# First reciprocal deviation moved ahead of the last group's bounding on GpSimd, and seven identity products between the last group's turns

**Profiler page.** The page is one execution under the profiler, slowest core; times in us unless marked ns, Lnnn a source line. Parts: engine busy times, 40 slices in busy tenths (PEclk is TensorE's granted clock), DMA queues, the critical chain, the costliest instruction groups (busy, mean ns, idle before and its releaser), DMA issues.

```text
span 299.2 us, 4133 instructions
## 1 busy us (share of the span) xinstructions
PE 247.5 (83%) x1250; PEld 174.4 (58%) x1250; DVE 218.5 (73%) x579; ACT 156.2 (52%) x396; POOL 165.9 (55%) x213
## 2 busy tenths in 40 slices
PE   0568799899869877779887887699999999998990
PEld 0435565546434447565545765486877877786780
DVE  7587667889734799674578969577677678769894
ACT  4035567466544625851608324455564666566780
POOL 5543168844592332494112372856676586657796
PEclk9997779999997999999999989979999999999998
DMA  6599200000000000000000000000000000000000
GB/s 192 106 283 290 62 4 0 0 2 0 1 0 2 0 0 0 3 0 0 3 0 0 2 0 0 2 0 1 0 2 2 0 0 2 1 0 9 21 18 26
DMA packets 16182, 7.75 MB, mean 26 GB/s; under 512 B 3041, under 2 KB 16033, under 8 KB 16161
## 3 DMA queue, kind: packets, MB, share of 16 engines
q1 hardware_dynamic: 14737, 6.40, 8.6%
q10 hardware_dynamic: 1424, 1.10, 1.2%
HBM read 6.97 MB, written 0.52 MB: 25 GB/s over the span
## 4 chain that ended last, share of the span: by engine, by line
PE 39%; DVE 31%; POOL 13%; ACT 8%; issue 4%; DMA 2%; SPq 1%; POOLq 0%; DVEq 0%; ACTq 0%
PE PS L1164 5%; PE PS L1165 5%; PE PS L1166 5%; PE PS L741 4%; POOL PT L406 4%; POOL ACP L463 3%; PE PS L867 2%; PE PS L853 2%; POOL PO L473 2%; PE PS L820 2%; DMA rows_b<-in_L_xattn_bv 2%; DVE ACD L1621 2%; DVE hmx L1543 2%; DVE mx L1317 2%; ACT YS L707 2%
## 5 line engine op out<-in xcount | busy, mean ns | idle before, releaser
L463 POOL TENSOR_TENSOR ACP<-ACP,YS 128x384 f32<-128x384 f32 x48 | 48.5, 1011 | 17.1 <-ACT YS L707 14.7
L707 ACT ACTIVATE YS<-PS,RW 128x384 f32<-128x384 f32 (+2 forms) x96 | 39.9, 473 | 29.7 <-PE PS L1166 24.6
L1621 DVE SCALAR_TENSOR_TENSOR ACD<-PS,RW,ACD 128x128 f32<-128x128 f32 (+2 forms) x88 | 41.4, 471 | 9.3 <-PE PS L1166 6.8
L1164 PE MATMUL PS<-WEh,XTh 128*128 128x512 f32 x96 | 42.6, 444 | 2.6 <-ACT YS L707 2.0
L406 POOL TENSOR_SCALAR PT<-PT 128x512 f32<-128x512 f32 x40 | 25.2, 630 | 27.9 <-ACT PT L551 26.0
L1166 PE MATMUL PS<-WEh,XTl 128*128 128x512 f32 x96 | 39.0, 406 | 0.0
L1165 PE MATMUL PS<-WEl,XTh 128*128 128x512 f32 x96 | 38.8, 405 | 0.0
L1317 DVE TENSOR_REDUCE mx<-PS 128x4 f32<-128x616 f32 x32 | 24.6, 792 | 10.3 <-PE PS L820 10.1
L551 ACT ACTIVATE PT<-PS 128x512 f32<-128x512 f32 x40 | 22.5, 597 | 10.5 <-PE PS L853 9.8
L1164 PEld LDWEIGHTS PS<-WEh,XTh 128*128 128x128 f32 x96 | 18.9, 197 | 7.1 <-ACT YS L707 2.4
L420 POOL TENSOR_TENSOR WEl<-WE,WEh 128x384 fp32r<-128x384 f32 x16 | 16.7, 1067 | 9.5 <-ACT WEh L576 9.5
(11 more groups left out here) (292 smaller groups left out, 565.2 us busy)
## 6 DMA issues: line engine op xcount, KB each, us to landing
WE<-in_L_ffn_q_proj SPq DMA_DIRECT2D x4, 256.0 KB, 4.8
WE<-in_L_ffn_k_proj SPq DMA_DIRECT2D x4, 256.0 KB, 4.9
WE<-in_L_ffn_v_proj SPq DMA_DIRECT2D x4, 256.0 KB, 5.1
OE<-in_L_ffn_o_proj SPq DMA_DIRECT2D x4, 256.0 KB, 5.0
X<-in_x SPq DMA_DIRECT2D x2, 256.0 KB, 3.2
WL<-in_L_xattn_W_f ACTq DMA_DIRECT2D x1, 512.0 KB, 5.0
out<-X SPq DMA_DIRECT2D x8, 64.0 KB, 1.5
WL<-in_L_xattn_W_f ACTq DMA_DIRECT2D x1, 256.0 KB, 5.1
```

Of the source, the lines that this page charges most:

```text
L463: added = pool.tensor_tensor(acc, first, part(e), ALU.add)
L707: last = act.activation(YS[:, slot, base + off:base + off + z - a], bank(2 + n % RING, z - a, off), ACT.Copy, scale=w[:, t, e:e + 1])
L1164: pe.matmul(bank(k), xh, wh, start=True, stop=False)
L1621: ins = v.scalar_tensor_tensor(acc, src, w, acc, ALU.mult, ALU.add)
```

**Timings so far.**

| | us |
|---|---|
| median of 3 runs | 299.27 (299.0 to 299.77) |
| profiled execution, its own time | 301.38 |
| profiled execution, span | 299.2 |
| TensorE busy | 247.5 (83%) |
| VectorE busy | 218.5 (73%) |
| GpSimd busy | 165.9 (55%) |
| ScalarE busy | 156.2 (52%) |
| mean granted TensorE clock | 0.961 |

**Computes.**

```python
x = x + _L0_xattn_ref(_layernorm(x, axis=-1), ctx_768, ...)   # 16 heads, 154 keys
x = x + _L0_ffn_ref(_layernorm(x, axis=-1), ...)              # down(silu(gate(x)) * up(x))
x = x + _L1_xattn_ref(_layernorm(x, axis=-1), ctx_768, ...)
x = x + _L1_ffn_ref(_layernorm(x, axis=-1), ...)

def _layernorm(x, axis=-1, eps=1e-05):
    m = jnp.mean(x, axis=axis, keepdims=True)
    v = jnp.var(x, axis=axis, keepdims=True)
    return (x - m) / jnp.sqrt(v + eps)
```

**Patch.** On GpSimd `ln_batch(2, 0)` moves from after the third unit of the last step to after the last unit of the step before. On VectorE its statistics move ahead of the conversion of the feed-forward weights. On TensorE `hold_clock` is defined earlier and called three times, for two, three and two products.

```diff
@@ gpsimd
                 if v % NU == NU - 1 and v // NU < NG:
                     spread_keys(1, v // NU)
-                if v == NU * (NI - 1) + 2:
+                if v == NU * (NI - 1) - 1:
                     ln_batch(2, 0)
@@ tensor
+            def hold_clock(k, n):
+
+                for _ in range(n):
+                    pe.matmul(bank(k, R), ident[:, :], ident[:, :], start=True, stop=True)
...
             pv_tail(NI - 1)
             pv_main(NI - 1)
             ffn_step(0, 0)
+            hold_clock(5, 2)
             turn_heads_sum(3)
+            hold_clock(5, 3)
             turn_heads(1)
+            hold_clock(5, 2)
             project(1)
             ffn_step(0, 1)
...
-            def hold_clock(k, n):
-
-                for _ in range(n):
-                    pe.matmul(bank(k, R), ident[:, :], ident[:, :], start=True, stop=True)
@@ vector
+            ln_stats_batch(2, 0)
             ffn_weights()
-            ln_stats_batch(2, 0)
             normalise(2)
```

**Effect.** The edit saved 0.8% of the run time.

| | before | after |
|---|---|---|
| median | 299.77 us (298.78 to 301.67, 17 runs) | 297.82 us (296.03 to 298.63, 17 runs) |
| profiled execution, its own time | 301.38 us | 297.11 us |
| profiled execution, span | 299.2 us | 295.0 us |

The ratio is 0.992, with a 95% interval from 0.9899 to 0.9941: some 1.8 to 3.0 us faster.

A forecast was written before the change was run, and what follows sets the result against it. From 81 to 92 us one chain sets the end: GpSimd's last-group bounding, TensorE's value products, then sums, turns and projection across ScalarE, VectorE and TensorE. 299.3 - 1.0 + 0.1 - 1.3 = 297.1 us, range 295.8 to 299.1.

The forecast's parts named there:

- The deviation's 1.0 us: Before the last group's value products: running the reciprocal deviation while GpSimd waits for exponentials saves 1.0 us, not 1.4.
- The products' cost of 0.1 us: On TensorE ahead of the head turns: two products need 0.5 us where 0.37 us is idle, costing 0.1 us.
- The clock's 1.3 us: At the projection and first gate and up products: a clock that stays up saves 1.3 us; chance about two in three.
- The forecast's way to slower: Clock falls all the same; earlier arrival sets off another half-speed stretch further on, 1.4 us or more: about 300.2 us; slower 0.09.

**Why the prediction had the total and missed the clock.**

Forecast were 297.1 us and 2.2 us gained: 1.0 us by moving the deviation ahead of the last group's bounding (GpSimd's limiting of the exponentials), 1.3 us by a clock that the seven identity products keep up, less 0.1 us for these products. Measured were 297.82 us and a ratio of 0.992 (0.9899 to 0.9941), 1.8 to 3.0 us gained, inside the range of 295.8 to 299.1 us.

The main cause of the gain is the move of the deviation and its statistics, not the products. With the move and no products the kernel ran at a ratio of 0.993 (0.9903 to 0.9956), and again at 0.995 (0.9926 to 0.9974); with the products and no move at 0.9997 (0.9976 to 1.0019). In the traces the move takes 1.55 us (16.67 to 15.12 us) off the way from the first batch's residual sum on VectorE after the attention to the second batch's.

- **The deviation's 1.0 us** held. With the deviation moved on GpSimd alone, without the statistics' new order and without products, that way shrank by 1.08 us (16.67 to 15.59 us). The cap was the one forecast: GpSimd gave up the 1.4 us of the two operations between its boundings, but TensorE turned feed-forward weights first and idled only 0.98 us ahead of the last group's value products, and that idle time is what went.
- **The statistics' order** was given no price of its own, and took 0.47 us off that way (15.59 to 15.12 us). The run times do not show it (297.59 us for the move with the statistics, 297.37 us without); at an equal mean clock they differ by an estimated 0.6 us (standard error 0.3). Before, the conversion of the feed-forward weights (0.75 us on VectorE) overlapped a bounding on GpSimd, which took 1.09 us where the median is 0.61 us, and the value products of the group before the last waited for it. With the statistics first, the conversion falls beside the deviation's small first operation, which then takes 0.61 us where it took 0.19 us, while GpSimd has little else to do. The Trainium skill (SBUF — State Buffer, Who interferes with whom) says that the two engines share a pair of ports, held for a whole instruction by the first to issue, and that VectorE's tensor_scalar can take that pair in its two-port modes. The trace agrees in kind: the bounding begun inside the conversion took 0.47 us longer, in each of the four profiles with the old order. It ended a little sooner than after a wait for the conversion's recorded end, which would have made it 1.23 us.
- **The products' cost of 0.1 us** held: 0.10 us alone (16.67 to 16.77 us), 0.09 us beside the move (15.12 to 15.21 us).
- **The clock's 1.3 us** is the step that failed. It read one profiled execution as the rule: there the granted clock fell to half, 1.2 GHz, from 91.8 to 95.2 us. A second profile of the same kernel has no fall at this place. Of five profiles without the products, of the kernel before and of the move, two have it, of three with them none: too few to say that the products do nothing, but the kernel with the products alone gains at most 0.24% (0.7 us). The size of one fall was about right, 1.40 us; that it is there in every execution, for the products to take away, was wrong.
- **The forecast's way to slower**, that sooner arrival sets off a half-speed stretch further on, is in part what came, though the kernel was not slower for it. (By the forecast's own terms, 298.4 us without the clock's gain and a stretch of 1.4 us, that way gives 299.8 us or more; its 300.2 us takes 1.8 us.) All three profiles that have the move of both deviation and statistics and no fall at 88 to 95 us have one between 128 and 140 us; none of the five others has. It cost 1.24 to 1.66 us on the way from the first batch's sum after the feed-forward to the second attention layer's end (60.5 us without it), about what a fall in the earlier stage costs. These three also reached that sum soonest, at 102.2 to 103.3 us, and the others at 103.4 to 106.6 us. But the latest with a fall and the earliest without are 0.07 us apart, and no run tested that sooner arrival is the cause.

That the total came out near the forecast is luck in part: most of the clock's share did not come, and an unpriced 0.47 us stood in for some of it. The path accounts for 1.45 us; the ratios say 1.8 to 3.0 us in the first comparison of the two kernels and 1.1 to 2.8 us (0.9935, 0.9908 to 0.9962) in a second one. At an equal mean clock the executions of the second one give an estimated 1.68 us (standard error 0.25), which 1.45 us fits; the changed kernel's mean clock was a little higher, 0.967 against 0.965. How much of the rest is clock and how much noise is not settled. Two patterns in the eight profiles of this and the neighbouring kernels show where clock can come in, both in stretches that the change leaves as they were, and no experiment tested either. The three executions that reached the last layer norm's input soonest (before 164.5 us) took 130.7 us from there to the end, the five later ones 132.1 to 132.8 us, with a half-speed stretch between 191 and 198 us that the three lack. And the first batch's sum after the attention came at 74.0 to 75.1 us in the five profiles with the deviation moved, at 75.4 to 75.7 us in the three others.

**What to carry to other kernels.**

Before filling a low-clock stretch with products that nothing reads, profile the unchanged kernel a second time: a fall that is not in both profiles is worth only its share of executions. Price a small operation on one engine also by what it overlaps on the other: moving a 0.75 us conversion on VectorE away from a bounding on GpSimd took 0.47 us off the path, almost half as much as the 1.08 us from taking 1.4 us of work out from between the boundings. And compare kernels by intervals between the same instructions in executions of equal clock: two profiles of the changed kernel agree to 0.01 us over 13 to 15 us, where medians of the kernel before, 299.26 to 299.77 us, differ by half a microsecond.

**What the runs showed of the hardware.**

The granted clock of one unchanged program, the kernel before, fell in one execution and not in another in the same stretch, with TensorE busy for the same 2.34 of 4 us from 88 us on: mean 0.97 and then 0.60 from 92 to 96 us, against 1.00 in both. The Trainium skill (TensorE: Matmul & The Clock Gate, Part 1: The HAM clock gate) says that how many products run slow at a kernel's start varies between its runs; these two profiles show the like in the middle of one. And in three of the four profiles in which an earlier stretch was shorter by the whole move, a fall came in a later, unchanged stage, where 60.5 us of identical work took 61.8 to 62.2 us; in the fourth, and in the four without that whole move, none did. That the one brings the other is not shown.
